# Four PSUM banks for the shared network's down products, and routing work spread differently over its groups

### Which function is being tuned?

```python
def ffn(hidden_states, gate_weight, Wg, Wu, Wd, Sg, Su, Sd):
    x = hidden_states.reshape(-1, H)
    scores = softmax(x @ gate_weight.T)
    group_scores = scores.reshape(T, NG, E // NG).max(axis=-1)
    _, gidx = top_k(group_scores, TG)
    ...
    topk_w, topk_i = top_k(where(smask > 0, scores, 0.0), K)
    flat = topk_i.reshape(-1)
    oh = one_hot(flat, E)
    pos = sum(cumsum(oh, axis=0) * oh, axis=-1) - 1
    slot = flat * C + minimum(pos, C - 1)
    buf = zeros((E * C, H)).at[slot].set(x[tok]).reshape(E, C, H)
    out = down(silu(buf @ Wg) * (buf @ Wu), Wd).reshape(E * C, H)   # per expert
    y = sum(out[slot].reshape(T, K, H) * topk_w[..., None], axis=1)
    shared = silu(x @ Sg.T) * (x @ Su.T) @ Sd.T
    return y + shared
x = x + tanh(g_ffn) * ffn(layernorm(x), ...)
```

### What does the change do?

The four down products of a group get a bank each (6, 7, 5 and 4) where they took turns on 6 and 7; the wait for the sums moves to the second gate block of the next group, which uses banks 4 and 5. In VectorE's order the sums come before the routing operations of the same gap, and the routing operations are cut and spread over other gaps, later than before. The count takes bank 7 and moves behind the fifth block, and the ranks no longer wait for the kept counts. The one-hot rows begin in the third block of group 2 where they began in the first, and they reach into group 3, and so do the lists; the token lists (slot_lists) are finished in the fifth gap of group 3 where it was the second. The first expert's banks are exchanged.

```diff
--- before.py
+++ after.py
@@ -351,13 +351,16 @@
         def gate_bank(m):
             return 2 + 2 * (m % 2)
 
+        def down_bank(q):
+            return (6, 7, 5, 4)[q]
+
         def hot_tiles(step):
-            n = (0, 2, 4, 6, 8, 10, 11, 13, 14, 15, NTOK)
+            n = (0, 2, 4, 5, 6, 7, 8, 10, 12, 14, NTOK)
             return range(n[step], n[step + 1])
 
         def cbank(par, m):
 
-            b0 = (2, 6)[(3 * par + m) % 2]
+            b0 = (6, 2)[(3 * par + m) % 2]
             return slice(b0, b0 + 2)
 
         block = ctx.enter_context(nc.Block())
@@ -673,6 +676,10 @@
                 nc.scalar.activation(hot[:, i % RING, 1, :, :], hot[:, i % RING, 1, :, :], ACT.Copy,
                                      scale=tok_id[:, i:i + 1]).then_inc(s_hot, 1)
 
+            def hot_ids_of(step):
+                for i in hot_tiles(step):
+                    hot_ids(i)
+
             for n_ in range(KH):
                 sh_hi(n_)
             act.wait_ge(s_x1s[1], 16 * (NT // 2))
@@ -690,17 +697,17 @@
                     if g == 1 and m == 0:
                         act.wait_ge(s_d, 1)
                         nc.scalar.activation(z1[:, :, 0:E], z0[:, :, 0:E], ACT.Exp).then_inc(s_exp, 1)
-                    if g == 2:
-                        if m < 4:
-                            over_copy(m)
-                        for i in hot_tiles(m):
-                            hot_ids(i)
+                    if g == 2 and m > 1:
+                        over_copy(m - 2)
+                        if m < 5:
+                            hot_ids_of(m - 2)
+                    if g == 3 and m < 3:
+                        hot_ids_of(7 + m)
                 if g + 1 < NGRP:
                     hiB(g + 1)
                 if g == 2:
-                    for q in range(GROUP):
-                        for i in hot_tiles(6 + q):
-                            hot_ids(i)
+                    for step in range(3, 7):
+                        hot_ids_of(step)
 
 
             def later(e, n=0):
@@ -1091,8 +1098,8 @@
             def best_groups():
                 each(lambda i: v.max(g8[:, i, :], g13[:, i, :]))
 
-            def mark_groups():
-                each(lambda i: v.match_replace(g13r[:, i, :], g8[:, i, :], g13[:, i, :], -BIG))
+            def mark_groups(tiles):
+                each(lambda i: v.match_replace(g13r[:, i, :], g8[:, i, :], g13[:, i, :], -BIG), tiles)
 
             def in_groups():
                 rlink(v.tensor_scalar(pen[:, :, :], g13r[:, :, 0:NG], -BIG, BIG, ALU.is_equal, ALU.mult))
@@ -1129,7 +1136,7 @@
 
             def counts():
                 dve.wait_ge(s_cnt, 1)
-                v.tensor_scalar(cm1[:, :], PS[:, 0, 0:E], -1.0, None, ALU.add).then_inc(s_cm1, 1)
+                v.tensor_scalar(cm1[:, :], PS[:, 7, 0:E], -1.0, None, ALU.add).then_inc(s_cm1, 1)
             pos = PS[:, 0:2, :].rearrange("p b (i e) -> p (b i) e", e=E)
 
             def within():
@@ -1212,7 +1219,7 @@
             def residB(g, q):
                 dve.wait_ge(s_dn, GROUP * g + q + 1)
                 dve.wait_ge(s_xr[q], 16 * (g + 1))
-                v.scalar_tensor_tensor(xrow[:, q, :], PS[:, 6 + q % 2, :], tg[:, 1:2], xrow[:, q, :],
+                v.scalar_tensor_tensor(xrow[:, q, :], PS[:, down_bank(q), :], tg[:, 1:2], xrow[:, q, :],
                                        ALU.mult, ALU.add).then_inc(s_res, 1)
 
             def productB(g, m):
@@ -1237,11 +1244,13 @@
                         step()
                 if g + 1 < NGRP:
                     loB(g + 1)
-                for q in range(GROUP):
-                    if g + 1 < NGRP:
+                    for step in gaps[6]:
+                        step()
+                    residB(g, 0)
+                    for q in range(1, GROUP):
+                        residB(g, q)
                         for step in gaps[6 + q]:
                             step()
-                        residB(g, q)
 
             for n_ in range(KH):
                 sh_lo(n_)
@@ -1250,16 +1259,20 @@
             for n_ in range(KH, KH + 6):
                 sh_lo(n_)
             stepB(0, [[lambda: keep_lgT(1), lambda: keep_logits(0)], [lambda: keep_lgT(2), lambda: keep_logits(1)],
-                      [lambda: keep_lgT(3), lambda: keep_logits(2)], [lambda: keep_logits(3), largest],
-                      [shifted, floored], [group_best],
-                      [best_groups, mark_groups], [in_groups, lambda: best_experts(early), lambda: best_experts(late)],
-                      [lambda: mark_experts(early), lambda: mark_experts(late)], [chosen]])
-            stepB(1, [[lambda: prefixes(0), lambda: prefixes(1)], [lambda: prefixes(2), lambda: prefixes(3)],
-                      [exp_sum, probabilities], [counts], [within, is_last], [last_past],
-                      [last_chosen, slot_number, kept], [kept_slots, lambda: token_slots(early), lambda: token_slots(late)],
-                      [kept_weights, row_weights, past, past_weights], [slot_ids, slot_parts]])
-            stepB(2, [[lambda m=m: hots(m)] for m in range(10)])
-            stepB(3, [[], [slot_lists], [], [], [], []])
+                      [lambda: keep_lgT(3), lambda: keep_logits(2)], [lambda: keep_logits(3), largest, shifted],
+                      [floored, group_best], [],
+                      [best_groups], [lambda: mark_groups(early)], [lambda: mark_groups(late)],
+                      [in_groups, lambda: best_experts(early)]])
+            stepB(1, [[lambda: best_experts(late), lambda: mark_experts(range(5))],
+                      [lambda: mark_experts(range(5, NTOK)), chosen],
+                      [lambda: prefixes(0), lambda: prefixes(1), lambda: prefixes(2), lambda: prefixes(3)],
+                      [exp_sum, probabilities], [], [counts],
+                      [within, is_last], [last_past, last_chosen], [slot_number, kept],
+                      [kept_slots, lambda: token_slots(early)]])
+            stepB(2, [[lambda: token_slots(late), kept_weights], [row_weights, past, past_weights],
+                      [slot_ids, slot_parts, lambda: hots(0)], [lambda: hots(1)], [lambda: hots(2)], [],
+                      [lambda: hots(3)], [lambda: hots(4)], [lambda: hots(5)], [lambda: hots(6)]])
+            stepB(3, [[lambda: hots(7)], [lambda: hots(8)], [lambda: hots(9)], [], [slot_lists], []])
 
 
             def later(e, n=0):
@@ -1513,6 +1526,8 @@
                 if n > 1:
                     pe.wait_ge(s_acB, n - 1)
                 for u in range(2 if m < 5 else 1):
+                    if m == 1 and u == 0:
+                        at_least(pe, s_res, GROUP * g)
                     for k in range(KH):
                         if m == 0 and u == 0:
                             if g == 0:
@@ -1532,12 +1547,12 @@
                     for m in range(5):
                         lo = SGU + m * H
                         for pa, pb in ((0, 0), (0, 1), (1, 0)):
-                            mm(PS[:, 6 + q % 2, :], actB[:, pa, m, q * P:(q + 1) * P], sh_part(pb, lo, H),
+                            mm(PS[:, down_bank(q), :], actB[:, pa, m, q * P:(q + 1) * P], sh_part(pb, lo, H),
                                start=(m == 0 and pa == pb), stop=False)
 
                 def rest():
                     for pb in range(2):
-                        last = mm(PS[:, 6 + q % 2, :], act5[:, q * P:(q + 1) * P], sh_part(pb, SGU + 5 * H, H),
+                        last = mm(PS[:, down_bank(q), :], act5[:, q * P:(q + 1) * P], sh_part(pb, SGU + 5 * H, H),
                                   start=False, stop=(pb == 1))
                     last.then_inc(s_dn, 1)
                 return whole, rest
@@ -1545,37 +1560,31 @@
             def downs(g, between):
                 (w0, r0), (w1, r1), (w2, r2), (w3, r3) = [down(g, q) for q in range(GROUP)]
                 pe.wait_ge(s_blo, 6 * g + 5)
-                if g > 0:
-                    pe.wait_ge(s_res, GROUP * g - 1)
-                else:
+                if g == 0:
                     pe.wait_ge(s_shlo, KH + 6)
                     pe.wait_ge(s_lgc, 4)
                 w0()
-                if g > 0:
-                    pe.wait_ge(s_res, GROUP * g)
+                if g == 1:
+                    pe.wait_ge(s_cm1, 1)
                 w1()
                 pe.wait_ge(s_blo, 6 * g + 6)
                 r0()
+                r1()
                 between(0)
-                r1()
-                between(1)
-                pe.wait_ge(s_res, GROUP * g + 1)
                 w2()
                 r2()
-                between(2)
-                pe.wait_ge(s_res, GROUP * g + 2)
+                between(1)
                 w3()
                 r3()
-                between(3)
 
             def count():
 
                 pe.wait_ge(s_pre, 1)
-                mm(PS[:, 0, 0:E], ones[:, :], pre[:, NTOK, :], start=True, stop=True).then_inc(s_cnt, 1)
+                pe.wait_ge(s_res, GROUP)
```

(33 more changed lines are left out.)

### What does the profiler show before the change?

How to read it: one execution, slowest core, us unless ns; L and a number is a source line. 1 busy time by engine, 2 the same in 40 slices (tenths; PEclk the granted TensorE clock), 3 DMA queues, 4 the chain that set the end, 5 groups by cost and what they waited for, 6 DMA issues and landing times.

```text
span 1160.2 us, 22615 instructions
## 1 busy us (share of the span) xinstructions
PE 1088.3 (94%) x6419; PEld 960.9 (83%) x6421; DVE 927.5 (80%) x1991; ACT 729.3 (63%) x1403; POOL 471.1 (41%) x362
## 2 busy tenths in 40 slices
PE   4999989988888999999999999999999999999982
PEld 3788866766666889999999999999999999999971
DVE  7777753464765379999999999999999999999951
ACT  3222233222142358888888888888888888888851
POOL 4445320000000116555555555555565565565433
PEclk9999989999998999999999999999999999999996
DMA  4463245120232359889899898899898898889738
GB/s 177 131 209 127 82 153 178 37 73 0 82 102 73 106 193 277 281 265 273 272 272 275 271 275 267 272 274 275 268 281 273 264 280 278 265 277 281 195 50 145
DMA packets 67937, 235.82 MB, mean 203 GB/s; under 512 B 12319, under 2 KB 12447, under 8 KB 59006
## 3 DMA queue, kind: packets, MB, share of 16 engines
q1 hardware_dynamic: 38942, 165.44, 42.1%
q0 software_dynamic: 28960, 69.96, 24.9%
HBM read 193.34 MB, written 48.36 MB: 208 GB/s over the span
## 4 chain that ended last, share of the span: by engine, by line
PE 84%; DVE 7%; issue 2%; ACT 2%; DMA 1%; POOL 1%; SPq 0%; POOLq 0%; DVEq 0%; ACTq 0%
PE PS L1684 24%; PE PS L1686 12%; PE PS L1700 11%; PE PS L1703 7%; PE PS L1616 4%; PE PS L1535 3%; PE PS L1391 3%; PE PS L1393 3%; PE PS L1392 3%; PE PS L1524 3%; PE PS L1525 3%; PE PS L1526 3%; PE PS L1500 1%; DVE hot L1179 1%; DVE hot L1181 1%
## 5 line engine op out<-in xcount | busy, mean ns | idle before, releaser
L1684 PE MATMUL PS<-xT,parts 128*128 128x384 f32 (+1 forms) x1536 | 431.1, 352 | 1.0 <-DVE guC L1298 1.0
L1686 PE MATMUL PS<-xT,parts 128*128 128x192 f32 (+1 forms) x1536 | 385.9, 251 | 0.0
L566 POOL DMA_INDIRECT out<-ot,tokc x128 | 224.9, 1757 | 273.0 <-ACT ot L760 212.7
L1684 PEld LDWEIGHTS PS<-xT,parts 128*128 128x128 f32 (+1 forms) x1536 | 274.7, 179 | 11.2 <-DVE guC L1298 1.3
L1686 PEld LDWEIGHTS PS<-xT,parts 128*128 128x128 f32 (+1 forms) x1536 | 278.4, 181 | 2.8
L1271 DVE TENSOR_TENSOR parts<-raw,parts 128x704 fp32r<-128x704 f32 x256 | 226.4, 885 | 4.7 <-ACT parts L715 0.2
L557 POOL DMA_INDIRECT xg<-token_rows,gtok x128 | 164.8, 1287 | 105.6 <-issue 46.5
L715 ACT ACTIVATE parts<-raw 128x704 fp32r<-128x704 f32 x256 | 199.2, 779 | 0.0
L1700 PE MATMUL PS<-parts,actC 128*128 128x512 f32 (+1 forms) x576 | 169.4, 402 | 0.3 <-DVE actC L1311 0.3
L1277 DVE TENSOR_TENSOR parts<-raw,parts 128x512 fp32r<-128x512 f32 (+1 forms) x192 | 130.2, 678 | 0.1
L739 ACT ACTIVATE xlC<-PS 128x384 f32<-128x384 f32 (+1 forms) x192 | 92.7, 483 | 56.4 <-PE PS L1686 56.3
(11 more groups left out here) (224 smaller groups left out, 1823.1 us busy)
## 6 DMA issues: line engine op xcount, KB each, us to landing
raw<-wgu SPq DMA_DIRECT2D x64, 1408.0 KB, 6.2
raw<-wdA SPq DMA_DIRECT2D x64, 512.0 KB, 4.8
raw<-wdB SPq DMA_DIRECT2D x64, 192.0 KB, 6.4
raw<-ctxT SPq DMA_DIRECT2D x4, 1024.0 KB, 10.2
token_rows<-x_rows SPq DMA_DIRECT2D x1, 4096.0 KB, 23.3
xrow<-x_rows SPq DMA_DIRECT2D x16, 256.0 KB, 3.0
out<-xrow SPq DMA_DIRECT2D x16, 256.0 KB, 3.0
out<-fb POOLq DMA_DIRECT2D x8, 512.0 KB, 11.1
```

What stands on the lines that cost most here:

```text
L566: pool.indirect_dma_start(out, bass.IndirectOffsetOnAxis(ap=tokc[0:n, e, c:c + 1], axis=0), ot[0:n, par, c, :], None, bounds_check=T - 1, ...
L1684: mm(PS[0:r, b0 + u, 0:2 * CAP], w_part(par, 0, lo, r), xT[:, par, k, :, :].rearrange("p t n -> p (t n)"), start=(k == 0), stop=False)
L1686: last = mm(PS[0:r, b0 + u, 0:CAP], w_part(par, 1, lo, r), xT[:, par, k, 0, :], start=False, stop=(k == KH - 1))
```

### How fast was the old version?

| what | value |
|---|---|
| median of 3 runs | 1162.25 us (1162.04 to 1163.75) |
| profiled execution | 1161.94 us, span 1160.2 us |
| TensorE (matmul) busy | 1088.3 us, 94% of the span |
| VectorE, ScalarE, GpSimd busy | 927.5, 729.3, 471.1 us |
| chain of work that ended last, TensorE's share | 84% |
| mean granted TensorE clock, whole span | 0.975 |
| granted clock, 236 to 306 us (shared network, end of group 0 and group 1) | 0.93 |
| granted clock, 306 to 371 us (group 2) | 0.95 |
| granted clock, 371 to 419 us (group 3) | 1.00 |
| TensorE busy, 306 to 371 us | 56.47 of 65 us |
| one issue of a gather (xg, L557) on GpSimd, mean | 1287 ns, 128 of them |

### Faster or slower?

| what | before | after |
|---|---|---|
| median | 1162.38 us (4 runs) | 1143.51 us (4 runs, 1140.26 to 1145.75) |
| profiled execution, span | 1160.2 us | 1142.2 us |
| shared network, from the last turning of logits to the first product of expert 0 | 217.32 to 418.84 = 201.52 us | 217.32 to 402.76 = 185.44 us |

A forecast was written before the change was run, and what follows sets the result against it. TensorE was taken to pace the shared network and the experts; 28 us of waits and slow products, 2.5 us left, gave 25.5 us saved, less 12 us for the gather wait: 13.5 us net, 1149 us, range 1142 to 1156.

The forecast's parts named there:

- 20.9 us of TensorE's waits: Shared network, 215 to 419 us: 9.2 us for sums, 8.5 us for one-hot rows, 3.2 us for counts; 2.5 us left.
- slow products: Shared network, behind the longer stops of TensorE: 1.7 us more at each of four places, about 7 us, would go.
- new wait: Turning of expert 0's rows: lists near 403, rows land near 412.5, TensorE wants them near 402.6; 10 us of waiting.
- the 2.5 us allowed for both: Idle time left in the shared network: late one-hot rows of two tiles in group 2 and the first turning of weights.
- the end of the 9.2 us for the sums: Before the next down products in the shared network: four banks remove the waits for the residual sums, 9.2 us.
- The case in which the one-hot waits come back: Groups 2 and 3 still paced by VectorE and ScalarE, gather wait 20 us: 1166 us; chance of slower 0.06.
- The slow products of that wait: Behind the wait for expert 0's gathered rows: 2 us of slower products.

### Why was the prediction right, and which term was too small?

The prediction said that 20.9 us of TensorE's waits in the shared network would shrink to 2.5 us, that some 7 us of slow products behind them would go too, that a new wait of 10 us for the gathered rows of expert 0 with 2 us of slow products would come, and that the net gain of 13.5 us would reach the end: 1149 us. The kernel took 1143.5 us. The gain is 5.4 us larger than forecast. Inside the shared network it is 2.6 us larger, mostly by a term that was too small, the slow products; the other 2.8 us lie outside, where the prediction had no term.

**The main cause.** The kernel is faster because TensorE no longer stands still in the shared network for the residual sums, the counts and most of the one-hot rows, and because the slow products behind those stops are gone. TensorE paces this stage and the experts behind it. With the new wait taken out (the turning of expert 0's rows moved between the last two down products) the shared network took 173.5 us instead of 201.5 us: 28.0 us less, 18.6 us of it idle time and 9.4 us slow products. The change as made gives 11.9 us of that back, because the row indices for the gather are now ready at 374.5 us, TensorE wants the gathered rows at 374.2 us, and they are there at 384.0 us; so 16.1 us remain. The experts took 700.6 us in both kernels, so that the saving in front of them stayed whole.

**The waits: right in size, the banks credited with too much.** Predicted 18.4 us less idle time, measured 18.6 us with the new wait taken out. The sums and the counts no longer hold TensorE at all; the one-hot rows hold it for 1.1 us and the turning of weights for 1.0 us, against the 2.5 us allowed for both. But the prediction put the end of the 9.2 us for the sums down to the four banks. With the banks alone in the old kernel 3.5 us of waits for the sums were left, and with everything but the banks 3.1 us: it is the banks together with VectorE's new order, sums before routing, that bring them to nothing.

**The new wait: right.** It was forecast at 10 us from the place of the lists, two issues and a gather of 7.4 us (403, 2.6 and 7.4 give 413.0, not the 412.5 written, so 10.4 us); it was 9.8 us, with gathers of 7.2 us. The case in which the one-hot waits come back and the wait for the gather grows to 20 us did not come. Its 1166 us was not worked out. With the turning moved behind three of the four down products the median fell to 1132.4 us, 11.1 us below the changed kernel, against the 12 us forecast for wait and slow products. The Trainium skill, "DMA: Bandwidth & Descriptors", section "Anatomy of one DMA — SWDGE (gpsimd) path", states a fit of 2.0 us and the bytes at 436 GB/s for one such transfer; for 128 rows of 2.3 KB that is 2.7 us, an estimate from that page. Here four gathers ran beside weight loads of 3.6 MB and took 7.2 us (median); by the page's figure the wait would have been some 5 us, an estimate too, and the measurement decides.

**The slow products: too small, the step that missed.** The prediction took 1.7 us for each of four places, 7 us in all, from one pair of rows (15 down products in 5.29 us behind a stop, 3.56 us without). TensorE's busy time for the same matmuls fell from 180.4 to 170.9 us, that is 9.4 us. Three of the four places cost what was priced. Behind the stops of 4.16 and 4.61 us for the sums, 15 down products took 5.29 and 5.31 us where the next ones took 3.56 and 3.57 us, 1.7 us more each; and the ranks and gate blocks behind the wait for the counts took 10.7 us, against 9.1 us for the same products in the version with the four banks alone, where the clock stayed at 1.00. What is left of the 9.4 us, some 4.3 us by subtraction, belongs to the string of one-hot waits in group 2, which the prediction took for one place of 1.7 us. The fifteen products behind its last two waits alone took 2.25 us more than the next fifteen:

```profile
358.21 0.56 PE L1597 MATMUL PS<-hot 128*128 128x128 f16 x6 [2.44 <-ACT hot L673]
359.95 0.82 PE L1597 MATMUL PS<-hot 128*128 128x128 f16 x6 [1.18 <-ACT hot L673]
360.53 5.93 PE L1535 MATMUL PS<-parts,actB 128*128 128x512 f32 x15
...
367.08 3.68 PE L1535 MATMUL PS<-parts,actB 128*128 128x512 f32 x15
```

The Trainium skill, "TensorE: Matmul & The Clock Gate", section "Terms", puts the penalty of time under a reduced clock at about that time times the share of the clock withheld. The trace agrees behind the stop of 4.16 us: 5.6 us at a mean granted clock of 0.70 give 1.7 us, and the products there took 5.29 - 3.56 = 1.73 us more. That the stop is what makes them slow was shown at the new wait. With identity products for TensorE to do in place of the wait, the thirty matmuls behind it took 7.08 us instead of 8.84 us; with the turning moved they took 6.96 us, at a clock of 1.00 beside transfers of 287 GB/s, so that the transfers are not the cause. The slow products of that wait were forecast at 2 us and cost 2.5 us.

**Outside the account.** The shared network explains 16.1 us of the 18.9 us. In the profiled pair the rest, 1.9 us of 18.0 us, lies behind the experts, where the change leaves the code as it was and the closing products differ. Before and after, by the timeline and the windows view:

```profile
1127.38 10.42 PE L1737 MATMUL PS<-last_p,over_p 128*128 128x512 f32 x32 [2.87 <-DVE last_p L1378]
...
1127.38:1137.80 10.42, 10.41 (x32) 7.94 (x32) 4.83 (x7) 4.62 (x8) 6.18 (x6) 0.71 0.55 85
```

```profile
1110.98 7.70 PE L1757 MATMUL PS<-last_p,over_p 128*128 128x512 f32 x32 [2.56 <-DVE last_p L1391]
...
1110.98:1118.70 7.72, 7.70 (x32) 5.89 (x32) 4.84 (x7) 4.64 (x8) 5.23 (x6) 1.00 0.51 70
```

The granted clock was 0.71 before and 1.00 after, behind stops of about the same length. The same 32 products took 9.23 to 9.26 us in the four other versions of the kernel that were run. So this part of the gain looks like luck with the clock and not like an effect of the change; as no version was profiled twice, that is not shown. The interval of the ratio (16.2 to 20.7 us) nearly reaches down to the 16.1 us.

**Banks or order.** With the four banks alone put into the old kernel, TensorE waited for the sums at the next gate blocks, 3.5 us, and the kernel took 1150.1 us. With everything but the banks, it waited 3.1 us for the sums before the third down products, and the stretch was 3.1 us longer than with them. Either half takes away most of the 9.2 us; both are needed for the last 3 us. The one-hot waits fell by the spreading: 8.1 us with the banks alone, 1.1 us with everything but the banks.

### What carries over to other kernels?

When work is moved later to empty a crowded stretch, look for the consumer at its far end: here the lists moved three blocks later, and 11.9 of 28.0 us were paid back at the gather that hangs on them. Move that consumer along with them: one line, the turning put behind three of the down products, gained 11 us more. Price a stop of TensorE as idle time and the slow products behind it, each stop from its own rows, and expect the second part to differ from one version to the next.

### What did the runs show of the hardware?

- A stop does not always leave slow products. Behind the same wait of 3.22 us for the counts the granted clock was 0.84 over 10.7 us in the kernel before and 1.00 in the kernel with the four banks alone. Ahead of the closing products a stop of 2.87 us was followed by 0.71 (before) and one of 2.56 us by 1.00 (after). Stops of 1.31 and 2.16 us for the sums left it at 1.00; those of 4.16, 4.61 and 9.77 us were all followed by products at a lower clock. Two stops of 2.44 and 1.18 us, with six short matmuls between them, were followed by 0.59 over 6 us. What decides for the stops in the middle stays open.
- The clock was 1.00 over 18 us of dense matmuls beside transfers of 238 GB/s, and over 7 us of down products beside 287 GB/s, so that transfers of this size alone do not lower it.
- A float32 product of a 128 by 128 identity with itself counts as two matmuls of 0.11 us each (160 for 80 in 18.02 us); the turnings of expert 0's rows count as one each (8 for 8).
